# A windowed-attention and convolution kernel on one core: its loop over four strips written out in line

### What is the reference?

```python
xn = (xw - mu) / jnp.sqrt(var + EPS) * ln_w
qkv = xn @ qkv_w.T + qkv_b
q, k, v = jnp.split(qkv, 3, axis=-1)
...
scores = jnp.einsum('bhnd,bhmd->bhnm', q, k) / jnp.sqrt(jnp.float32(QD)) + bias
attn = jax.nn.softmax(scores, axis=-1)
o = jnp.einsum('bhnm,bhmd->bhnd', attn, v)
...
o = o @ proj_w.T + proj_b
...
x = x + o
y = jax.lax.conv_general_dilated(x, cw1, (1, 1), 'VALID') + cb1[None, :, None, None]
a, b = jnp.split(y, 2, axis=1)
y = a * jax.nn.sigmoid(b)
yp = jnp.pad(y, ((0, 0), (0, 0), (1, 1), (1, 1)), mode='edge')
y = jax.lax.conv_general_dilated(yp, cw2, (1, 1), 'VALID') + cb2[None, :, None, None]
y = jnp.where(y >= 0, y, 0.1 * y)
return x + y
```

### What does the change do?

The loop is replaced by its 84 steps in line, on all five engines. With an integer step, each wait value, slot use, DRAM address and halo row is a constant. The order of the work, the tiles, the waits and the transfers stay. The functions called by a body are not edited; each already has a path for an integer step.

```diff
-MAIN_FROM, MAIN_TO = 12, 96
...
         def iterations(eng, body):
-            for g in range(MAIN_FROM):
-                body(g // SLOTS, g % SLOTS)
-            with eng.Fori(MAIN_FROM // SLOTS, MAIN_TO // SLOTS) as turn:
-                for phase in range(SLOTS):
-                    body(turn, phase)
-            for g in range(MAIN_TO, NSTRIP + LONGEST + 1):
+            for g in range(NSTRIP + LONGEST + 1):
                 body(g // SLOTS, g % SLOTS)
```

### What did one profiled run look like?

One profiled execution on the slowest core, in us unless ns is written; L12 is line 12 of the kernel. 1 busy time (PEld: TensorE's weight loads), 2 busy tenths in 40 slices (PEclk: granted clock), 3 DMA queues, 4 the chain that ended last, 5 costly groups with the idle time before them and its releaser, 6 DMA issues.

```text
span 2122.2 us, 61724 instructions
## 1 busy us (share of the span) xinstructions
PE 2009.7 (95%) x25558; PEld 1461.5 (69%) x25558; DVE 1491.6 (70%) x3195; ACT 1052.5 (50%) x2123; POOL 1131.0 (53%) x868
## 2 busy tenths in 40 slices
PE   5899999999999999999999999999999999999998
PEld 3577667676676766767767667676676766767776
DVE  5877667676676766767767667676676766767762
ACT  4555445454454544545545445454454544545551
POOL 2555556464555555555555546565555545545653
PEclk7999999999999999999999999999999999999999
DMA  2133223232232322323232323232233322323324
GB/s 85 43 88 95 74 81 88 74 94 73 76 93 75 90 78 77 91 73 89 78 85 81 88 80 87 74 94 75 75 88 80 88 78 79 88 72 93 94 71 111
DMA packets 100239, 174.96 MB, mean 82 GB/s; under 512 B 56227, under 2 KB 56678, under 8 KB 99846
## 3 DMA queue, kind: packets, MB, share of 16 engines
q1 hardware_dynamic: 99974, 170.71, 29.9%
HBM read 31.54 MB, written 28.31 MB: 28 GB/s over the span
## 4 chain that ended last, share of the span: by engine, by line
PE 93%; issue 4%; DVE 1%; DMA 1%; SPq 1%; ACT 1%; POOL 0%; POOLq 0%; DVEq 0%; ACTq 0%
PE psum L1137 37%; PE psum L971 9%; PE psum L928 6%; PE psum L1083 4%; PE psum L1023 4%; PE psum L916 4%; PE psum L992 4%; PE psum L1008 4%; PE psum L1049 4%; PE psum L1035 3%; PE psum L1085 3%; PE psum L1084 3%; PE psum L902 2%; PE psum L1065 2%; PE psum L1066 2%
## 5 line engine op out<-in xcount | busy, mean ns | idle before, releaser
L833 POOL TENSOR_TENSOR max_diag<-row_max,consts 128x768 bf16<-128x768 f32 x192 | 289.3, 1523 | 489.4 <-DVE row_max L643 489.2
L1137 PE MATMUL psum<-y_a,w_a 128*96 128x384 f32 x1728 | 417.9, 369 | 21.8 <-issue 17.0
L1137 PE MATMUL psum<-y_b,w_b 128*96 128x384 f32 x1728 | 367.0, 348 | 0.0
L1137 PEld LDWEIGHTS psum<-y_a,w_a 128*96 128x96 f32 x1728 | 271.8, 172 | 120.3 <-issue 92.6
L843 POOL TENSOR_TENSOR x_l<-x,x_h 96x768 fp32r<-96x768 f32 x96 | 173.6, 1808 | 264.5 <-ACT x_h L480 264.5
L643 DVE TENSOR_REDUCE row_max<-psum 128x12 f32<-128x768 f32 x192 | 183.8, 957 | 176.4 <-PE psum L971 167.8
L1137 PEld LDWEIGHTS psum<-y_b,w_b 128*96 128x96 f32 x1728 | 280.7, 165 | 25.9
L869 POOL TENSOR_TENSOR x<-x,positive 96x384 f32<-96x384 f32 x192 | 193.0, 1005 | 168.8 <-DVE x L735 168.8
L653 DVE RECIPROCAL r_sum<-psum 128x384 f32<-128x384 f32 x96 | 245.5, 2558 | 41.1 <-PE psum L1035 41.1
L471 ACT ACTIVATE e_sb<-psum 128x768 f32<-128x768 f32 x192 | 155.8, 812 | 211.2 <-PE psum L1023 211.2
L506 ACT ACTIVATE positive<-psum 96x384 f32<-96x384 f32 x192 | 93.4, 487 | 276.5 <-PE psum L1137 276.5
(11 more groups left out here) (107 smaller groups left out, 4340.5 us busy)
## 6 DMA issues: line engine op xcount, KB each, us to landing
y_b<-y_a SPq DMA_DIRECT2D x96, 367.5 KB, 3.4
x_in<-in_x SPq DMA_DIRECT2D x96, 288.0 KB, 3.0
out<-x SPq DMA_DIRECT2D x96, 288.0 KB, 2.6
y_a<-y_low SPq DMA_DIRECT2D x96, 122.5 KB, 2.7
y_b<-y_low SPq DMA_DIRECT2D x96, 122.5 KB, 2.6
y_c<-y_low SPq DMA_DIRECT2D x96, 122.5 KB, 2.4
y_c<-y_low SPq DMA_DIRECT2D x96, 122.4 KB, 2.3
y_c<-y_low SPq DMA_DIRECT2D x96, 122.2 KB, 2.3
```

The source lines that it names most:

```text
L833: nc.gpsimd.tensor_tensor(max_diag[:, r, :], row_max[:, r].unsqueeze(2).broadcast_to([128, 12, N]), samepos[:, :].unsqueeze(1).broadcast_t ...
L1137: mm = nc.tensor.matmul(bank(BK_CONV2[j], slice(0, C), slice(0, HALF)), weights, rhs, start=(m == 0), stop=(m == 2 * TAPS + 2))
```

### How long did it take before?

| what | value |
|---|---|
| time, median of 3 runs | 2112.71 us (2112.62 to 2113.18) |
| profiled execution: its own time | 2124.21 us |
| profiled execution: span | 2122.2 us |
| granted TensorE clock, mean | 0.954 |
| instructions in the trace | 61724 |
| PE busy | 2009.7 us (95%) |
| DVE / ACT / POOL busy | 1491.6 / 1052.5 / 1131.0 us |
| chain that ended last | PE 93%, issue 4%, DVE 1%, DMA 1%, SPq 1%, ACT 1% |
| DMA queue q8, instruction | 254 packets, 4.16 MB, 0.8% of 16 engines |
| DMA queue q14, instruction | 11 packets, 0.09 MB |

### What happened to the run time?

Run time went down by 6.3%.

The kernel with everything in line takes 1980.03 us (1978.63 to 1980.67, 4 runs) against 2112.94 us (2112.62 to 2114.22, 4 runs): a ratio of 0.9369, 95% interval 0.9353 to 0.9385, or 132.9 us less.

What follows compares the result with a forecast made beforehand. TensorE was taken to bound the kernel, with only loop edges to save: 2112.7 - 141.0 = 1971.7 us, set at 1973 us because some of the profiled execution's extra 11.5 us may be in the edges; range 1964 to 1988 us.

Steps and rivals of the forecast that it cites:

- TensorE bounds the kernel, only the edges can be saved: Steps without a loop edge: 19.99 us, PE busy throughout, DVE next with 15.49 us; only steps with an edge can shorten.
- An edge is a fetch and a fall of the clock: At TensorE's 20 jumps back: 3.6 us idle of 6.68 us per edge, code brought in; the rest slow work, clock 0.87.
- Straight code is no dearer: Code in line should run as the seven steps behind the loop do: 139.95 us, 19.99 us each.
- The rival that straight code would outrun its supply: Each of the 96 steps pays the 7.05 us that 20 pay: 2649 us; chance of slower 0.02.
- the loop's code is fetched anew in each turn and the long program fetches no more: Instruction queue: 4.16 MB, 67 bytes for each of 61724 executed instructions, taken as no extra fetching in line.
- The size of the gain: Steps between marks 213.34 and 1893.57 us: 141.0 us too much for 20 edges, 7.05 us each, all saved.

### Why was the prediction right?

**The main cause.** The change took away 20 jumps back of TensorE, one at each edge, where a turn of the loop ends and the next begins. At each, TensorE stood still because the code at the loop's head had to be fetched again, and the standstill brought its clock down. Measured: with TensorE alone in line and the other engines in loops the kernel took 1981.95 us; with TensorE alone in a loop it took 2120.1 us, the time of the kernel before. With all loops kept, but TensorE's jump announced in advance and the loop's head at the start of a fetch block, it took 1980.11 us, that of the program in line (1980.03 us).

**TensorE bounds the kernel, only the edges can be saved: right.** In the kernel before, one step across an edge took 26.67 us, and one without 19.99 us with PE busy throughout; a step is as long in line (20.00 us). With the other four engines in line around a looping TensorE the time was 0.9996 of that before (0.9986 to 1.0006), so neither their jumps nor their computed waits mattered.

**An edge is a fetch and a fall of the clock: right.** The prediction only read the fetch out of the trace; the runs then showed it. An instruction that only says where the jump will go removed the pause at the head and took the kernel from 2120.57 to 2020.78 us, the jump still there. Most of the rest was a second pause of 1.62 us a jump, a few matmuls later, for the next block of code; it went when the head was moved to the start of a block (1980.11 us). The Trainium skill (Runtime: NRT & Kernel Launch, Instruction fetch mechanics) says that instruction memory is refilled in sequence by 16 KiB blocks, and that a taken branch out of the held window "forces a DMA fetch of the target page before execution can continue". These traces agree: 4.16 MB came in 254 packets, 16.4 KB each, and TensorE's loop took 52 packets more than its program in line. The size holds for TensorE's queue alone: the packets of the other instruction queue hold about 8 KB each (0.52 MB in 63).

The clock's part was measured without any jump. Twenty pauses of 2.58 us, made in the program in line by a wait for another engine, took the kernel from about 1980 to 2085.75 us, 106 us, of which the pauses themselves are 51.7 us. Where the clock stayed at 1.00 the step took 22.85 us; where it fell to 0.87, 25.35 us. A step across a jump lost 6.68 us in the same two kinds: 3.65 us idle and 3.03 us of slower work. The Trainium skill (TensorE: Matmul & The Clock Gate, What's actually happening) says that the clock depends on how busy the array has recently been, and that the moment of the change shifts from run to run. The fall behind a pause agrees with the first; with the second agree the runs of this kernel, from 2071.04 us at a mean clock of 0.973 to 2087.43 us at 0.961.

**Straight code is no dearer: right.** The seven steps behind the loop of the kernel before had shown 19.99 us each, and in the kernel after the 84 steps from 211.61 to 1891.04 us take 19.99 us on average. The rival that straight code would outrun its supply, at 2649 us, did not happen. One remark beside it was wrong in its working and too broad: that the loop's code is fetched anew in each turn and the long program fetches no more, from 67 bytes for each instruction of all engines. The queue it read serves TensorE alone; per matmul and weight load of TensorE (2 x 25558) it brought some 81 bytes in the loop and 65 in line, by its 4.16 and 3.31 MB. So the remark holds for TensorE (254 packets in the loop, 202 in line), whereas the other queue brought 11 packets with the other engines in loops and 63 with them in line. That those loops' code was mostly kept fits their jumps costing nothing.

**The size of the gain: a little too large.** The edges were priced at 141.0 us from the profiled execution, and this was taken from the timed median of 2112.7 us, which gave 1971.7 us and, with 1.3 us for doubt, 1973 us. The measured gain is 132.9 us, so 6.65 us an edge and not 7.05. Price and base came from different executions: the profiled one took 2124.21 us, 11.5 us more. The prediction put 1.3 us of these into the edges, where the price differs by 141.0 - 132.9 = 8.1 us. Taken from the profiled execution's own time the sum is 2124.21 - 141.0 = 1983.2 us, and the profiled execution after took 1980.54 us. The range of 1964 to 1988 us allowed for the difference.

What made the profiled execution 11.5 us longer is not settled. It isn't the profiler as such: a loop with 9 jumps instead of 20 took 2047.83 us profiled and 2048.5 us in the median. The same kernel took 2120.57 us in a later set of runs, 6.93 us an edge, while programs without the pauses took 1980.03, 1981.95 and 1980.11 us. So it is the edges whose price differs from one set of runs to another, by 0.3 to 0.4 us each. Edges of one execution differ by more: in the trace of the kernel before the 20 steps across an edge took 25.93 to 28.10 us, 27.04 on average. Three of them (stretch, length, busy us (x instructions) of PE, weight loads, DVE, ACT and POOL, granted clock, DMA share, GB/s):

```profile
387.74:415.38 27.64, 24.37 (x267) 16.96 (x267) 15.24 (x33) 10.91 (x23) 11.76 (x10) 0.81 0.26 69
562.18:589.55 27.37, 24.34 (x267) 16.97 (x267) 15.24 (x33) 10.90 (x23) 11.75 (x10) 0.81 0.27 70
1432.40:1458.33 25.93, 22.91 (x268) 16.08 (x267) 15.21 (x33) 10.91 (x23) 11.79 (x10) 0.87 0.23 59
```

In six of the 20 PE is busy for 24.05 to 24.37 us at a clock of 0.81 or 0.82, in the other fourteen for 22.90 to 23.27 us at 0.87 or 0.88; its idle time goes from 2.94 to 4.50 us. So both parts of an edge vary, and a few more or fewer long falls of the clock would be enough for the 8 us. That they are the reason is not shown, as no run of 2112 us has a trace.

### What carries over to other kernels?

When the engine that bounds a kernel runs a loop with a long body (some 2100 matmuls and weight loads a turn here), look at the first instructions of the body for idle time without a releaser, and compare a step across the edge with one inside: 26.67 against 19.99 us here, once in four steps. Writing the loop in line removes it, and so do a hint of the jump's target and a loop head at the start of a fetch block (1980.11 us with 20 jumps left); the loops of the four engines with slack could stay (2120.1 us without them, 2120.57 us with them).

Count a pause of TensorE by more than its length, since the clock may fall behind it: 2.58 us of pause cost up to 5.4 us. And take a saving read from a trace off that trace's own time, not off a median from other executions.

### What did the runs show of the hardware that was not expected?

- A jump back of TensorE cost two pauses, one behind the other: 2.7 to 2.8 us ahead of the first matmul of the loop (55.7 us for 20) and 0.81 to 1.31 us more a few matmuls on. The hint alone doesn't hide the second one: it was 1.62 us a jump with the hint, and none with the hint and the head at a block's start.
- With the fetches out of the way, 20 jumps and the computed waits of five engines cost nothing that could be measured: 1980.11 us against 1980.03 us in line.
- Two pauses of the same 2.58 us, in the same place of the step, differ by 2.5 us in what they cost, by the clock alone. Pauses of 1.30 to 2.04 us, with the hint, left the clock at 1.00 in 18 of 20 steps. The kernel with the 20 pauses of 2.58 us ran from 2071.04 us at a mean granted clock of 0.973 to 2087.43 us at 0.961.
